# One-core two-layer transformer block: inputs laid out transposed by the host, the first head group projected first, its score stacks made by selection matmuls

### What does this kernel compute?

```python
x = x + L0(x)                                   # per token: x1 = x @ (I + rotation)
g = cond @ gw.T + gb; b = cond @ bw.T + bb      # per batch and channel
n = g * x * rsqrt(mean(x*x) + eps) + b
q, k, v = n @ Wq.T, n @ Wk.T, n @ Wv.T          # 16 heads of 16
p = softmax(q @ k.T / 4); x = x + (p @ v) @ Wo.T
n = g2 * x * rsqrt(mean(x*x) + eps) + b2
out = x + (silu(n @ gate_w.T) * (n @ hid_w.T)) @ out_w.T
```

### What does the change do?

The host lays the inputs out: x by chunk with channels on partitions (`xt`), the attention weights turned (`wt`), the feed-forward weights turned (`ft`), gains (`gwt`), and one table `coef` with the small parameters, biases and the signs of the quaternion product. The device computes the same values from these.

- No PE transposes of x, of the attention weights, of the small parameters and of the feed-forward weights remain. `x_t` is loaded directly.
- `W` comes in two parts; POOL makes the low parts from SBUF (before: DVE from PSUM). DVE copies x1 out of PSUM (before: ACT).
- The projections start with j = 0, 1 of chunks 0 and 1 (8 heads, batch 0); j = 2, 3 of these chunks move into the tail. Their parts are cut by POOL, as are those of all later tiles.
- The stacks of group 0 are made on PE: `SEL` multiplies `qk_parts` with 0/1 matrices `sel` (8 tiles of 2 matmuls), ACT copies the q tiles into `q_st[0]`, and DVE adds a column of ones to the k tiles, which also writes the ones rows of `k_st[0]`. Those rows are copied to the other slots by 4 transfers.
- `FW` is no PE item any more: POOL cuts `f_raw` directly, at steps 7 to 48, and ACT issues the loads at steps 4, 12, ... 44.
- SP's queue follows `prep`: each tile is saved where it is made.

```diff
-        fw_steps = [half_done + d for d in (31, 32, 37, 38, 45, 46, 50, 51, 55, 56, 60, 61)]
-        placed |= {step: ("FW", n) for n, step in enumerate(fw_steps)}
-        fw_loads = {half_done + 24: 0} | {fw_steps[2 * r - 1] + 1: r for r in range(1, 6)}
+        fw_loads = {8 * r + 4: r for r in range(6)}
+        fw_steps = {8 * r + 7 + i: 2 * r + i for r in range(6) for i in range(2)}
...
-        prep = [("x_T", 0), ("bias",), ("W",), ("L0", 0), ("SC", 0), ("x_T", 1), ("L0", 1), ("SC", 1), ("xs_T", 0)]
-        prep += [("x_T", 2), ("L0", 2), ("xs_T", 1)] + qkv(0) + [("SC", 2)] + qkv(1)
-        prep += [("switch",), ("xs_T", 2), ("x_T", 3), ("L0", 3)]
-        tail, pending = qkv(2)[:4] + [("xs_T", 3)] + qkv(2)[4:] + qkv(3), list(first_items)
-        prep += tail[:tiles_first] + [("item", it) for it in pending[:maxima_first]] + [("SC", 3)]
+        maxima_first = 2
+        early = [("W", 0), ("L0", 0), ("SC", 0), ("L0", 1), ("xs_T", 0), ("SC", 1), ("W", 1), ("L0", 2),
+                 ("QK", 0, 0), ("QK", 0, 1), ("xs_T", 1), ("SC", 2)]
+        early += [("SEL", w, pair, 0) for pair in range(PAIRS) for w in (1, 0)]
+        early += [("V", 0, 0), ("QK", 1, 0), ("QK", 1, 1), ("V", 0, 1)]
+        early += [("SEL", w, pair, 1) for pair in range(PAIRS) for w in (1, 0)]
+        tail = [("L0", 3), ("SC", 3), ("QK", 0, 2), ("QK", 0, 3), ("xs_T", 2), ("V", 1, 0), ("V", 1, 1),
+                ("QK", 1, 2), ("QK", 1, 3)] + qkv(2) + [("xs_T", 3)] + qkv(3)
+        pending = list(first_items)
+        prep = early + [("switch",)] + [("item", it) for it in pending[:maxima_first]]
...
+            for step in prep:
+                what, rest = step[0], step[1:]
+                if what == "L0" and rest[0] + 2 < NCH:
+                    wait_filled(sp, "L0", rest[0], 1)
+                    load_x(rest[0] + 2)
+                elif what == "QK":
+                    save_parts(*rest)
+                    if rest == (1, 1):
+                        load_stack(1)
+                    elif rest == (1, 3):
+                        load_stack(2)
+                elif step == ("item", ("max", 1)):
+                    copy_ones()
+                elif step == ("item", ("T", 0)):
+                    load_max(0)
...
+            def low_weights(i):
+                pool.wait_ge(w_hi_ready, i + 1)
+                hi, lo = (w_hi[:, i, :, :], w_lo[:, i, :, :]) if i < 3 else (wo_hi[:, :, :], wo_lo[:, :, :])
+                nc.gpsimd.tensor_tensor(lo, w_raw[:, i, :, :], hi.bitcast(f32), ALU.subtract).then_inc(w_lo_ready, 1)
...
+                if step in fw_steps:
+                    n = fw_steps[step]
+                    pool.wait_ge(f_loaded, 16 * (n // 2 + 1))
+                    nc.gpsimd.tensor_copy(fw_dst(n, 0), f_raw[:, n % 2, :]).then_inc(fw_hi_ready, 1)
+                    pool.wait_ge(fw_hi_ready, n + 1)
+                    nc.gpsimd.tensor_tensor(fw_dst(n, 1), f_raw[:, n % 2, :], fw_dst(n, 0).bitcast(f32), ALU.subtract
+                                            ).then_inc(fw_ready, 1)
...
+                elif what == "SEL" and rest[0] == 1:
+                    _, pair, c = rest
+                    wait_filled(dve, *step)
+                    nc.vector.tensor_scalar(k_st[0][:, pair, c * CW:(c + 1) * CW], bank_of(*step), ones_col[:, 0:1], None,
+                                            ALU.add).then_inc(free_sem(*step), 1)
...
+                elif what == "SEL":
+                    w, pair, c = rest
+                    pe.wait_ge(sel_ready, 1 + 4 * PAIRS)
+                    wait_evacuated(pe, "QK", c, w)
+                    wait_bank(pe, *step)
+                    parts = qk_parts[part_buffer(c, w)]
+                    nc.tensor.matmul(bank_of(*step), sel[:, pair, w, 0, :], parts[:, 0, :], start=True, stop=False)
+                    nc.tensor.matmul(bank_of(*step), sel[:, pair, w, 1, :], parts[:, 1, :], start=False, stop=True
+                                     ).then_inc(tile_filled, 1)
```

More of the change, by code:

```diff
@@ L203, in max_items @@
             first = HU + LEAD + 2 * step
[L204 to L207, removed]
+            return [("max", first), ("max", first + 1)] if first < UNITS else []
         def side_items(step):
@@ L246, in build, with direct, part_buffer @@
             pending = pending[take:]
+        def direct(c, j):
+            return c < BCH and j < DIRECT
+        qk_tiles = [step[1:] for step in prep if step[0] == "QK"]
+        qk_no = {tile: i for i, tile in enumerate(qk_tiles)}
+        rest_no = {tile: i for i, tile in enumerate(tile for tile in qk_tiles if not direct(*tile))}
+        def part_buffer(c, j):
+            return 4 + j if j < DIRECT and c % 2 else j
         ring, width = [0], [8]
-        plan_tile(("par",), 7)
         def plan_ring(key):
@@ L272, in build @@
         prep_total = list(bank_total)
+        last_use = {}
+        for key, (n, _, _) in plan.items():
+            if key[0] in ("QK", "V"):
+                last_use[key[1]] = max(last_use.get(key[1], (0, ())), (n, key))
         OUT_LAG = 2
@@ L586, in split_maxima @@
                                         ALU.subtract).then_inc(nmax_split, 1)
+            for step in prep:
+                if step[0] == "SC":
+                    inverse_root(0, step[1])
+                elif step[0] == "W":
+                    for i in range(2):
+                        low_weights(2 * step[1] + i)
+                elif step[0] == "xs_T" and step[1] >= DVE_NORMS:
+                    low_part(step[1])
+                elif step == ("item", ("T", 0)):
+                    split_maxima(0)
+                elif step[0] == "QK" and not direct(*step[1:]):
+                    c, j = step[1:]
+                    n = rest_no[c, j]
+                    wait_evacuated(pool, "QK", c, j)
+                    parts = qk_parts[part_buffer(c, j)]
+                    nc.gpsimd.tensor_tensor(parts[:, 1, :], qk_rest[n % 3][:, :], parts[:, 0, :].bitcast(f32),
+                                            ALU.subtract).then_inc(parts_ready, 1)
             def normalise(n):
@@ L739, in _ @@
                     act.wait_ge(inv_ready, c + 1)
+                    for pair in range(2):
+                        wait_evacuated(act, "L0", c, pair)
                     wait_filled(act, "xs_T", c - 2, 1)
@@ L1143, in do_item @@
             def do_item(item):
-                what, n = item[0], item[1]
-                slot = max_slot(item)
+                n = item[1]
                 if max_no[item] >= 2:
@@ L1313, in _ @@
                             scores(s, i)
-                for item in items[1:-1] if pair else items:
-                    do_item(item)
                 for item in side_items(s) if s < NSTEP else []:
```

399 lines of the change are left out of this document (172 added, 227 removed).

### What does the profiler show before the change?

The page is one execution under the profiler, slowest core; times in us unless marked ns, Lnnn a source line. Parts: engine busy times, 40 slices in busy tenths (PEclk is TensorE's granted clock), DMA queues, the critical chain, the costliest instruction groups (busy, mean ns, idle before and its releaser), DMA issues.

```text
span 617.4 us, 11073 instructions
## 1 busy us (share of the span) xinstructions
PE 579.6 (94%) x4466; PEld 327.8 (53%) x4466; DVE 389.1 (63%) x438; ACT 390.8 (63%) x776; POOL 148.4 (24%) x165
## 2 busy tenths in 40 slices
PE   4797789599999999999999999999999999999998
PEld 4686355233333333334444333333346988888887
DVE  5442567489999999987877989999112452121211
ACT  3556223388888888888888887787786442222221
POOL 2101123000000000012452532212332464323322
PEclk9899769699999999999999999999999999999999
DMA  6149480900520701602401610111110001000011
GB/s 193 40 152 158 167 136 12 222 11 5 76 30 4 104 2 29 80 4 45 61 2 23 84 39 2 37 37 36 37 35 1 1 2 35 1 29 6 1 35 34
DMA packets 19284, 31.01 MB, mean 50 GB/s; under 512 B 3587, under 2 KB 11403, under 8 KB 19235
## 3 DMA queue, kind: packets, MB, share of 16 engines
q1 hardware_dynamic: 14962, 25.61, 21.2%
q10 hardware_dynamic: 4272, 4.72, 2.5%
HBM read 19.47 MB, written 10.75 MB: 49 GB/s over the span
## 4 chain that ended last, share of the span: by engine, by line
PE 82%; DVE 5%; DMA 4%; ACT 4%; issue 2%; SPq 1%; ACTq 0%; POOL 0%; DVEq 0%
PE psum L1108 27%; PE psum L1129 23%; PE psum L1227 21%; PE psum L1082 5%; DVE nmax L964 5%; PE psum L1211 4%; PE psum L1261 2%; ACT prob L809 2%; DMA k_st<-scr_qk 2%; DMA scr_qk<-qk_parts 1%; ACT ot L816 1%; DMA w_raw<-in_L_cond_Wo 1%; SPq L482 1%; PE psum L1170 1%; ACT squares L676 0%
## 5 line engine op out<-in xcount | busy, mean ns | idle before, releaser
L964 DVE TENSOR_REDUCE nmax<-psum 128x1 f32<-128x1024 f32 x256 | 310.6, 1222 | 62.0 <-PE psum L1129 61.8
L809 ACT ACTIVATE prob<-psum 128x512 f32<-128x512 f32 x512 | 277.6, 597 | 58.1 <-PE psum L1211 30.2
L1129 PE MATMUL psum<-k_st,q_st 48*128 48x512 f32 x512 | 188.8, 464 | 9.6 <-DVE nmax L964 5.7
L1211 PE MATMUL psum<-q_st,k_st 50*128 50x512 f32 x512 | 190.6, 451 | 6.5 <-ACT prob L809 6.0
L1227 PE MATMUL psum<-prob,v_sb 128*17 128x256 f32 x2048 | 162.2, 389 | 4.6 <-ACT ot L816 4.2
L1129 PEld LDWEIGHTS psum<-k_st,q_st 48*128 48x128 f32 x512 | 77.5, 193 | 116.6 <-DVE nmax L964 65.6
L1211 PEld LDWEIGHTS psum<-q_st,k_st 50*128 50x128 f32 x512 | 78.1, 187 | 20.8 <-ACT prob L809 18.6
L1066 DVE TENSOR_TENSOR h_f<-psum,silu_g 128x512 f32<-128x512 f32 x32 | 22.1, 691 | 95.1 <-PE psum L1108 88.6
L1227 PEld LDWEIGHTS psum<-prob,v_sb 128*17 128x17 f32 x2048 | 34.7, 96 | 86.8 <-ACT prob L809 62.9
L865 ACT ACTIVATE silu_g<-psum 128x512 f32<-128x512 f32 x32 | 19.1, 596 | 78.7 <-PE psum L1108 78.6
L654 POOL TENSOR_TENSOR h_lo<-h_f,h_hi 128x512 fp32r<-128x512 f32 x32 | 41.5, 1296 | 71.1 <-ACT h_hi L841 71.1
(11 more groups left out here) (130 smaller groups left out, 584.2 us busy)
## 6 DMA issues: line engine op xcount, KB each, us to landing
scr_qk<-qk_parts SPq DMA_DIRECT2D x16, 512.0 KB, 4.0
q_st<-scr_qk SPq DMA_DIRECT2D x48, 128.0 KB, 4.7
k_st<-scr_qk SPq DMA_DIRECT2D x48, 128.0 KB, 7.7
x_in<-in_x SPq DMA_DIRECT2D x3, 512.0 KB, 3.9
out_x<-attn SPq DMA_DIRECT2D x3, 512.0 KB, 2.9
f_raw<-in_L_cond_gate_w ACTq DMA_DIRECT2D x2, 512.0 KB, 3.8
f_raw<-in_L_cond_hid_w ACTq DMA_DIRECT2D x2, 512.0 KB, 4.8
f_raw<-in_L_cond_out_w ACTq DMA_DIRECT2D x2, 512.0 KB, 3.7
```

The lines of the kernel that those rows point to most:

```text
L809: nc.scalar.activation(prob[(GH * s + h) % PR][:, :], e_bank("S", s, h), ACT.Exp).then_inc(e_used, 1)
L964: nc.vector.tensor_reduce(out=nmax[:, b, e, pair, t:t + 1], in_=slot, axis=AX.XY, op=ALU.max, negate=True).then_inc(max_used, 1)
L1129: return nc.tensor.matmul(max_slot(item)[:, half, :], q_st[g % SLOTS][rows, pair, lt * P:(lt + 1) * P], k_st[g % SLOTS][rows, pair, half * ...
L1211: nc.tensor.matmul(e_bank("S", s, i), k_st[g % SLOTS][rows, pair, kt * P:(kt + 1) * P], q_st[g % SLOTS][rows, pair, half * HALF:(half + 1) ...
```

### What were the times without the change?

| | us |
|---|---|
| median of 3 runs (619.2 to 622.55) | 619.46 |
| the profiled execution's own time | 619.63 |
| its span | 617.4 |
| PE busy | 579.6 (94%) |
| ACT busy | 390.8 (63%) |
| DVE busy | 389.1 (63%) |
| POOL busy | 148.4 (24%) |

### Faster or slower?

New time over old: 0.960, so faster.

The changed kernel takes 598.76 us in the median of its runs (593.21 to 605.52), the kernel before in the same comparison 621.0 (619.2 to 626.97): a ratio of 0.960, with a 95% interval of 0.949 to 0.970. The profiled execution took 593.21, its span is 591.4 at a mean granted clock of 0.991; before it was 619.63, 617.4 and 0.970. The medians and ranges of this document have all executions, the ratios and intervals leave out those more than 1.5% above the fastest of their kernel (here the one of 605.52). Forecast were 590.5 in the range of 582 to 603: the direction and most of the mechanism held. The gain came out 2.7 us smaller in the profiled execution than the sum (26.4 for 29.1), and the median lies 8.3 us above the forecast. The profiled execution is the fastest of ten that were taken of the change.

What follows compares the result with a forecast made beforehand. The loop's first half was taken as bound by PE and DVE, the preparation by a chain of waits. Gains of 18.8 (preparation), 1.6 (loop start) and 8.7 (feed-forward) sum to 29.1 us: 619.63 to 590.5, range 582 to 603, own range 586 to 597.

Steps and rivals of the forecast that it cites:

- To the first `rot` product: Start of preparation: DVE's chain for `rot` shortened by 3.7 us and begun 0.7 us earlier, `rot` ready at 7.4 us.
- To the first projection tile: Preparation, from `rot` through scaling and turning chunk 0: first tile at 21.1 us, against 33.4 before.
- To the first max item: Preparation: six tiles 8.4, a turn 0.9, selection tiles 3.7, waits 3.6 us; first max item at 37.7.
- the far bound of 14.4: Preparation: upper bound in us for the 8 selection tiles, should their matmuls go like `rot`'s float32 ones; 3.7 was taken.
- To the first exponential: The preparation's tail: max items, tiles, PE's stand and last save put the first exponential at 96 us, 18.8 less than before.
- SP's second chain: Preparation's end: slot 2's stack, saves and maxima's write on SP, fourth save at 89.6, last tile saved at 94.9 us.
- SP's queue sets the end: Rival, chance 0.20: slot 2's stack delays the later saves; first exponential at 104, gain there 10.8 us, time 598.5.
- The loop's start: First part of the loop: half clock there had cost 3.3 us; half of it, 1.6 us, counted as gained.
- The feed-forward items: Loop: these items leave PE, six saving 0.86 us each and six 0.59, together 8.7 us.
- a warm tail: Rival, chance 0.20: tail without half clock, SP in time; first exponential at 91, loop at full clock, time 583.8 us.
- only the loop gaining: Rival, chance 0.05: the tail stretches until the last save comes where it came before; time 611 us.
- half clock through the tail: Rival, chance 0.05: the change is slower; with all 49 us of PE's tail work at half clock, 640 us.

Runs made afterwards that it cites:

- best2: `best` with slot 2's stack loaded 10 us into the loop and tiles (0, 2), (0, 3) ahead of the last `rot` product: 581.97 us, 0.938 of the kernel before.
- xs3: The change with chunk 3 turned two tiles earlier, ahead of the two V tiles of chunk 2: 592.94 us, 0.954 of the kernel before.
- sp: The change with slot 2's stack loaded behind the last save of parts: 599.73 us, 0.963 of the kernel before.
- best: `xs3sp` with max items only behind list entries holding a tile, and V's and Wo's weights cut behind the first projection tile: 584.60 us, ratio 0.939.
- xs3sp2: The change with chunk 3 turned two tiles earlier and slot 2's stack loaded some 10 us into the loop: 589.01 us, 0.947 of the kernel before.
- bfw: The kernel before with only the feed-forward part: weights laid out by the host, cut on POOL in steps 7 to 48: 613.46 us, ratio 0.987.
- again: The changed kernel run once more, no edit: 597.59 us, 0.960 of the kernel before.
- xs3sp: The change with both the edits of `xs3` and `sp`: 593.77 us, 0.949 of the kernel before.

### Why was the prediction right, and where it was off?

The range of 582 to 603 held the median of 598.76; my own range of 586 to 597 did not. The errors were in the sizes of terms, and two of them offset one another.

- **To the first `rot` product:** 7.4 forecast, 7.29 measured.
- **To the first projection tile:** 21.1, measured 22.25. Scaling and turning took what they were given; the first chunk of the product took 6.4 us (7.29 to 13.7, where ACT's second pair of squares is released) for the 5.3 of 3.5 and 1.8, so the tokens were scaled at 18.0 in place of 16.7. PE ran slowly for longer than the 3.6 us that I took from the earlier trace rows: it did 6 matmuls from 9 to 11 and 11 from 13 to 15, although the granted clock of both windows is 1.00.
- **To the first max item:** 37.7, measured 38.47, so this step was 0.4 us shorter than forecast. The selection tiles took 28.73 to 30.64 and 36.45 to 38.47, 3.9 us for the 3.7 taken from the projection matmuls; the far bound of 14.4 played no part. The blocks on VectorE were two, as charged. POOL's two subtractions (from 22.97 to 25.56) ran beside the scaling of chunk 1, four instructions that took 3.10 us where 1.14 is their time alone. The first two took 1277 and 1374 ns, the others 341 and 343 (below the four together, then the first two, min/median/max ns):

```profile
23.14 3.10 DVE L961 TENSOR_SCALAR xs<-x,inv_rms 128x256 f32<-128x256 f32 x4 [1.22 <-POOL inv_rms L568]
```

```profile
L961 DVE TENSOR_SCALAR xs<-x,inv_rms x2: 1277/1326/1374, 23.1 to 24.3; 128x256 f32<-128x256 f32 x2
```

  That is 1.96 for the 2.1 charged, and less than two whole subtractions. In `best2` nothing of POOL's runs beside it, and no scaling of x takes longer than 356 ns:

```profile
L963 DVE TENSOR_SCALAR xs<-x,inv_rms x12: 346/350/356, 16.8 to 31.8; 128x256 f32<-128x256 f32 x12
```

- **To the first exponential:** 96, measured 101.34. The step that failed is the size of the tail's terms. 0.8 us of the 5.3 was inherited. The part up to the turn of chunk 3 (78.53 for 76.4) took 1.3 more: pauses of 2.12 and 0.40 us between max items and half clock, where I had added 1.6 in all. PE's stand was foreseen (4.3 counted from the turn; 3.81 measured), but the turn itself and the one max item stood in line with it: 5.6 us from turn to tile, 1.3 more. The four tiles and three max items behind it took 11.4 us (84.09 to 95.51, where ACT cuts the last of them) for the 9.3 of 7.6 and 1.7, so 2.1 more. At full clock a tile takes 1.59 us here and a max item 0.66, which makes 8.3 for the 7.6; the rest is the half clock, 3.1 us where 1.7 were given. From that cut to the exponential it took 5.8 for 6.0. Together the 5.3. At the tail's end, in ACT's, SP's and PE's timelines:

```profile
95.51 0.60 ACT L723 ACTIVATE qk_parts<-psum 128x512 fp32r<-128x512 f32 x1 [1.16 <-PE psum L1116]
```

```profile
97.99 0.36 SPq L472 DMA_DIRECT2D scr_qk<-qk_parts  x1
```

```profile
100.73 0.72 PE L1209 MATMUL psum<-q_st,k_st 50*128 50x512 f32 x3
```

  I had also left out the two V tiles of chunk 3, behind which the first score matmul stands on PE's list. But they cost next to nothing. The last save lands 3.1 us behind its issue at 97.99, at 101.1, and in `xs3`, `sp` and `best` the exponential follows such a landing by 0.26 us: that gives 101.35. The first score matmul starts at 100.73, and in `best2` and `xs3sp2` the exponential follows its start by 0.61: that gives 101.34. The two ends met within a tenth of a microsecond.
- **SP's second chain:** it was forecast rightly as a sum: the maxima's write was to land at 86.8 (80.1 + 4.7 + 2), and landed at 87.8. The parts were not: the stack's time does not end ahead of the write but falls into it, so that the write by itself took 10.1 us and not 2. The chain cost the change nothing: the fourth save landed at 91.2, 4.3 us ahead of the last tile's cut. In `xs3`, where that cut would have come earlier, it did decide, and the exponential came 4.3 us earlier and no more. The rival "SP's queue sets the end" had the right mechanism and waited behind the first chain.
- **The loop's start:** 1.6 forecast, 4.3 measured. I halved the price of the half clock because PE would still wait; PE waited 0.31 us, and the clock held. This term was too small by 2.7 and paid for half of the tail's miss; that the sum came out so near is in this part luck.
- **The feed-forward items:** 8.7 forecast, 8.2 measured, alone (`bfw`) as within the change; POOL's 22.7 us cost nothing there.
- **The rivals:** a warm tail (first exponential at 91, loop at full clock) is what `best` and `best2` came to, not the change; only the loop gaining, and half clock through the tail, are out: the exponential came 13.4 us earlier and the tail had some 10 us at half clock, not 58.
- **The spread** was not in the forecast. The median lies 5.5 us above the profiled execution because the stretches at half clock differ: behind PE's stand one lasts 7 us in one profiled execution and 16 in the other. The row that could have warned was the range of the kernel before; I took one execution's clock as the kernel's. The profiled execution is right by the signs that I had named; `again` shows two of my signs of being wrong, some 22 us of the tail at clock 0.50 and a first exponential at 106.54. That the forecast meets the profiled execution within 3 us is in this part luck too: its sum is that of an execution with short stretches at half clock.

### What carries over to other kernels?

Walk each engine's list from the last wait to the next stage word by word: a turn and a max item that stand in line with a wait, and a small transfer behind big ones on the same queue, are what the tail and `xs3` lost here, and the selection matmuls, whose price was unknown, came out as estimated. When a critical wait is taken away, look for the second chain that ends just behind it: here it ended 4.3 us behind, either repair alone gave half a per cent or nothing, and with two more edits they gave two. Cost a pause of PE by what the clock does behind it as well, and compare executions by their granted clock before explaining a difference by the code.

### What did the runs show of the hardware?

- A microsecond at half clock cost about 0.42 us of span, in the change (10 executions) and in the kernel before (43) alike; one execution at a mean clock of 0.837 lost some 0.2 by the same working.
- The same stand of 3.81 us at the same place was followed by 7.5 us at half clock in one execution and 16 in another; a wait of 0.6 us at the loop's start by 22 us (`xs3sp`), 20 us (`sp`) or none (`best`); pauses of 0.53 and 0.40 us by some 3 us (`best`), of 1.10 and 0.40 by none (`best2`). The kernels with fewer pauses have the higher mean clocks (0.996 to 1.000 in `best2`, 0.966 to 0.991 in the change), but no run here tells from a pause alone whether the clock falls.
- POOL's two subtractions blocked two of VectorE's scalings of one SBUF tile into another (1277 and 1374 ns for 341) but left its reductions from PSUM alone: 1221 ns beside them as without.
